# A constant bfloat16 product behind each of the first batch's score products in both cross attentions

### Which function is being tuned?

```python
def _L0_xattn_ref(q, k, v, Wq, bq, Wk, bk, Wv, bv, Wo, bo):
    Q = _split_heads(q @ Wq.T + bq)        # 16 heads of 8
    K = _split_heads(k @ Wk.T + bk)
    V = _split_heads(v @ Wv.T + bv)
    scores = jnp.einsum('bhqd,bhkd->bhqk', Q, K) / SCALE
    m = jax.lax.stop_gradient(jnp.max(scores, axis=-1, keepdims=True))
    exp_scores = jnp.exp(scores - m)
    attn = exp_scores / (jnp.sum(exp_scores, axis=-1, keepdims=True) + 1e-09)
    out = jnp.einsum('bhqk,bhkd->bhqd', attn, V)
    ...
    return out @ Wo.T + bo
```

### What does the change do?

Behind each of the first batch's `natural` steps from the second on (r = 1 to 7), one product of the constant tile is issued into PSUM bank 5: 128 rows, 128 columns of weights, 512 columns moving, bfloat16. Bank 5 has just held the second batch's queries, so TensorE first waits until ScalarE has copied them (`x_qt`). There are 7 such products in each of the two cross attentions, 14 in all.

```diff
                 for r in range(8):
                     natural(0, r)
+                    if r >= 1:
+                        pe.wait_ge(s("x_qt"), 2 * l + 2)
+                        keep_warm(1, 5)
                     if r in (3, 5, 7):
                         max_transpose(0, (r - 3) // 2)
                 max_transpose(0, 3)
```

### What does the profiler show before the change?

One profiled execution on the slowest core, in us unless ns is written; L12 is line 12 of the kernel. 1 busy time (PEld: TensorE's weight loads), 2 busy tenths in 40 slices (PEclk: granted clock), 3 DMA queues, 4 the chain that ended last, 5 costly groups with the idle time before them and its releaser, 6 DMA issues.

```text
span 412.4 us, 5371 instructions
## 1 busy us (share of the span) xinstructions
PE 345.5 (84%) x1984; PEld 213.2 (52%) x1989; DVE 274.1 (66%) x705; ACT 136.9 (33%) x269; POOL 67.2 (16%) x76
## 2 busy tenths in 40 slices
PE   6967887949997799799999889977989976974980
PEld 2655555836563452354478556555455333643880
DVE  4256998697426644769566978978534477576665
ACT  0565671003433345244400171200243501365330
POOL 3402847000002200000000122001200001323100
PEclk9886997559999899999999899995867998587997
DMA  7600000000000000000000300000000000000000
GB/s 272 218 1 2 1 0 2 0 0 0 2 0 26 2 2 0 2 1 1 0 2 2 102 2 2 2 0 2 1 0 2 2 0 0 0 2 1 0 27 25
DMA packets 5068, 7.22 MB, mean 18 GB/s; under 512 B 1331, under 2 KB 3891, under 8 KB 4915
## 3 DMA queue, kind: packets, MB, share of 16 engines
q1 hardware_dynamic: 5043, 6.89, 5.0%
HBM read 6.36 MB, written 0.52 MB: 17 GB/s over the span
## 4 chain that ended last, share of the span: by engine, by line
PE 58%; DVE 26%; ACT 6%; issue 6%; POOL 2%; DMA 1%; POOLq 0%; DVEq 0%; ACTq 0%
PE ps L564 5%; DVE Mx L1247 4%; PE ps L636 4%; PE ps L638 4%; PE ps L661 3%; DVE mxp L1325 3%; PE ps L577 2%; PE ps L888 2%; PE ps L545 2%; ACT bd L962 2%; PE ps L581 2%; DVE fst L1583 2%; DVE st L1192 2%; PE ps L425 2%; PE ps L505 2%
## 5 line engine op out<-in xcount | busy, mean ns | idle before, releaser
L1685 POOL TENSOR_TENSOR rstd<-veps,half 128x4 f32<-128x4 f32 x14 | 14.4, 1030 | 243.0 <-DVE veps L1197 220.4
L1247 DVE TENSOR_REDUCE Mx<-ps 128x4 f32<-128x1024 f32 x32 | 36.9, 1217 | 9.2 <-PE ps L425 9.2
L1325 DVE TENSOR_REDUCE mxp<-ps 128x8 f32<-128x616 f32 x32 | 23.9, 796 | 22.2 <-PE ps L545 22.2
L564 PE MATMUL ps<-Qh_f,Kbd 32*103 32x512 f32 x96 | 27.1, 757 | 1.6 <-ACT mneg L1050 1.6
L425 PE MATMUL ps<-bd,Qp 128*128 128x512 f32 x64 | 23.6, 475 | 4.6 <-ACT Qp L967 3.3
L545 PE MATMUL ps<-Kbd,Qh_f 32*128 32x308 f32 x128 | 23.3, 537 | 0.9 <-DVE mxp L1325 0.9
L860 PE MATMUL ps<-wm_sb,xnT 128*128 128x512 f32 x32 | 20.0, 766 | 4.0 <-ACT big L1153 3.2
L565 PE MATMUL ps<-mneg,indT 32*103 32x512 f32 x48 | 21.3, 977 | 0.0
L1531 DVE TENSOR_TENSOR big<-ps,Wtab 128x512 f32<-128x512 f32 x32 | 19.8, 683 | 1.7 <-PE ps L769 1.6
L1064 ACT ACTIVATE aux<-ps 103x512 f32<-103x512 f32 x32 | 16.8, 599 | 12.4 <-PE ps L565 12.4
L888 PE MATMUL ps<-wm_sb,big 128*128 128x128 f32 x128 | 16.9, 298 | 4.7 <-ACT big L1160 4.7
(11 more groups left out here) (332 smaller groups left out, 744.0 us busy)
## 6 DMA issues: line engine op xcount, KB each, us to landing
wm_sb<-wm_dram SPq DMA_DIRECT2D x1, 1728.0 KB, 7.9
wm_sb<-w_dram SPq DMA_DIRECT2D x2, 512.0 KB, 3.9
cst<-consts_dram SPq DMA_DIRECT2D x1, 640.0 KB, 4.1
x_tm<-x_dram SPq DMA_DIRECT2D x2, 256.0 KB, 3.8
rowsb<-rows_dram SPq DMA_DIRECT2D x1, 512.0 KB, 5.6
wb_sb<-wb_dram SPq DMA_DIRECT2D x1, 512.0 KB
out_dram<-aux SPq DMA_DIRECT2D x2, 256.0 KB, 2.8
wr_sb<-wr_dram SPq DMA_DIRECT2D x1, 320.0 KB, 6.8
```

The source lines that it names most:

```text
L564: mm(ps[0:CW, g, :], Kbd[rows, l, b, cols], QTx[rows, b, :], start=True, stop=False)
L1247: V.tensor_reduce(Mx[:, j, b, 4 * g:4 * g + 4], ps[:, pair:pair + 2, :].rearrange("p v (h n) -> p (v h) n", n=NS), AXX, ALU.max).then_inc( ...
L1325: V.tensor_reduce(mxp[:, b, j, 64 * u:64 * u + 64:HD].rearrange("p (v h) -> p v h", v=2), ps[:, bank:bank + 2, 0:4 * NC].rearrange("p v (h ...
```

### How long did it take before?

| | |
|---|---|
| time, median of 3 runs | 414.66 us (409.2 to 415.63) |
| the profiled execution's own time | 414.23 us |
| its span in the profile | 412.4 us |
| its mean granted TensorE clock | 0.874 of full speed |
| busy: TensorE, VectorE, ScalarE, GpSimd | 84%, 66%, 33%, 16% of the span |
| chain that ended last: TensorE, VectorE, ScalarE | 58%, 26%, 6% of the span |

### What happened to the run time?

The edit saved 0.67% of the run time.

The kernel with the change takes 407.72 us (median of 22 runs, 405.0 to 411.5), the kernel before 411.87 us (median of 22 runs, 408.31 to 418.8). The ratio is 0.9933, with a 95% interval of 0.991 to 0.9957: faster by 0.4 to 0.9%; the medians differ by 4.15 us, 1.0%. The profiled execution of the kernel after took 407.73 us, with a span of 405.9 us and a mean granted clock of 0.923; before it was 412.4 us and 0.874.

The account below looks back on a forecast made before the run. VectorE was taken to bound the maxima, TensorE at a lowered clock the stretch behind. The full 6.1 us of clock gain would give 408.6 us; counting about 4.5 us, with products nearly free, gave 410 us, range 406 to 415 us.

Parts of the forecast that it names:

- The fourteen products cost almost nothing: First batch's maxima: step and product need 0.70 us together, inside VectorE's 0.72 us per maximum, so the products add almost nothing.
- An upper estimate of 6.1 us from the clock: Stretches behind the first batch's maxima: a kept clock gives back 1.3 us in the first pass, 4.8 us in the second.
- I take about 4.5 us of the 6.1: Behind both passes' maxima: only about 4.5 us gained, as TensorE still waits after the last product and may lose its clock.
- The way to the slower side: Maxima: the clock falls anyway or earlier, products delay them, 3.8 us fully exposed, 418.4 us; slower by over 2%: chance 0.03.
- Some executions seem to keep the clock already: Runs before the change: their spread, 409.2 to 415.63 us, is about the second pass's loss, so some seem to lose no clock.

### Why was the prediction right, and which of its terms was mis-sized?

The prediction was 410 us with a range of 406 to 415 us and faster by about 1%; measured were 407.72 us and 0.67% (0.4 to 0.9%) faster. The main cause of the measured gain is TensorE's clock behind the first batch's maxima, above all in the second cross attention: without the products that stretch took 15.57 us at a clock of 0.56, with them 12.06 us at 0.86, and 11.05 us at 1.00 in a kernel that had the products in the second cross attention alone. A second effect took more than half of the clock's gain back: each pass of maxima became 1.5 us longer. That the forecast came out is in part luck: a discount on the gain, made for another reason, stood in for part of this cost. The 410 us were also counted from a median of three runs, 414.66 us, where 22 runs gave 411.87 us.

- **"The fourteen products cost almost nothing": wrong, and the mis-sized term.** I set a step (one call of `natural`) at 0.43 us and a product at 0.27 us, 0.70 us together, just inside VectorE's 0.72 us per maximum. But 0.43 us was the rate of three steps that follow each other; even and odd steps use different halves of TensorE's rows (0 to 63 and 64 to 127) and overlap. A product on all 128 rows between them ends this: in the chain of the kernel after a step holds TensorE for 0.72 us and the product for 0.32 us, 1.04 us. The step alone would still have kept VectorE's pace; the product's time on top of it is what shows. The maxima went from 5.75 to 7.27 us, 1.5 us a pass and 3.0 us in all. Runs that took the cause apart: the same seven products in pairs behind the odd steps, so that half of the steps stay neighbours, 6.00 us; on 32 rows, which leaves the other rows free, 5.75 us; 64 columns in place of 512 on all rows, still 6.21 us at a clock of 0.99. Whether the overlap ends because all rows are taken or because products of 32 and of 128 rows alternate, no run separates.
- **"An upper estimate of 6.1 us from the clock": right in kind and nearly in size.** With the products moved into TensorE's idle time, where they cost the maxima nothing, the two passes (first maximum to the second batch's transposes) took 16.78 and 16.79 us against 17.81 and 21.31 us before: 5.5 us.
- **"I take about 4.5 us of the 6.1": too much by the ratio.** With full clock in both passes the change gives 17.81 + 21.31 - 2 x 18.32 = 2.5 us, close to the measured 0.67% of 411.87 us, 2.8 us; the medians of all runs differ by 4.15 us. The discount was made for the clock falling all the same. That does happen (0.86 behind the second pass of the profiled execution), but the larger debit was the 3.0 us above, which my sum set at nothing.
- **The way to the slower side** put 3.8 us for fully exposed products, should the clock fall. Nearly that much, 3.0 us, was exposed, though at the full clock; it didn't turn the sign because the second pass had more to give back. With the products in the first cross attention alone no gain could be measured (ratio 0.9983, 0.9944 to 1.0022), with them in the second alone the kernel was faster by the ratio (0.9912, 0.986 to 0.9965), though the medians of all runs differ by 1.0 us only.
- **"Some executions seem to keep the clock already": not shown.** In the five passes without products that were profiled the clock behind the maxima was 0.56 to 0.86, never 1.00. How much was lost did vary: the same first pass took 17.8 us in two profiled executions and 21.3 us in a third. The spread of the runs can also come from elsewhere: the stretch ahead of the first pass, which no kernel changes, took 129.3 to 134.2 us in the profiled executions.
- **The profiled span overstates the change.** Between the two profiled executions 6.5 us disappeared, of which the two passes hold 1.5 us. The rest lies where no instruction differs, and outside the two passes the profiled spans of all kernels ranged from 368 to 374 us.

What stays open: with the products in the idle time the kernel took 403.99 us and 404.54 us in two sets of runs (ratios 0.9803 and 0.9816, the weaker bounds 0.9852 and 0.9868), and 403.56 us with them in the second cross attention alone. That is about 7 to 8 us faster, where the two passes account for 5.5 us and the second alone for 4.5 us. It is the same with the products in pairs (404.15 us, about 7 us faster, 4.0 us of it in the passes) and with products of 32 rows (ratio 0.9886, 0.9804 to 0.9968, and no gain in the passes that were profiled). So differences of 2 to 5 us between these kernels have no cause shown here, and the change's own gain is of that size: what the products do is read from the passes, and the time only agrees with it. Behind the second pass the profiled executions took 94.6 to 95.5 us to the end where the clock had fallen to 0.56 to 0.58, and 92.5 to 95.5 us where it had not; this would fit a further gain there, but the ranges overlap and no run tests it.

### What carries over to other kernels?

A product that only keeps the clock belongs where TensorE waits for another engine, not between products that overlap by using different rows: the same seven products cost 1.5 us between the steps, 0.25 us in pairs that left every second step beside its neighbour, and nothing in the wait behind the steps while the clock was up; with them there the kernel was 2% faster in place of 0.7%, of which the passes account for 1.3%. When a filler's price is worked out, take the duration of the neighbours as they run with it, not the rate at which they run back to back. And before a gain of a few us is read off two profiles, look at how far the stretches that weren't touched moved by themselves.

### What did the runs show of the hardware that was not expected?

- Not every added product was followed by a higher clock. Behind seven products of 32 rows and 512 columns it was 0.86 and 0.56 in the two passes, behind seven of 128 rows and 64 columns 0.83 and 0.57 (one profiled execution each), and 0.56 to 0.86 in five passes without any; behind seven or fourteen of 128 rows and 512 columns between the steps it was 1.00 in six of eight profiled passes and 0.86 in two. The Trainium skill, page "TensorE: Matmul & The Clock Gate", Part 1, says that TensorE's default state is the throttled one and that activity releases it; these runs agree in so far as the clock stayed at 1.00 in most passes with added products of 128 rows and 512 columns, and in none without. But in the kernel before the profile shows TensorE busy in all of the 4 us from 310 to 314 us, at a granted clock of 0.50.
- Steps on different rows overlap, and one product across all rows undoes it: 0.43 us a step back to back, 0.72 us with such a product on either side. The same page of the Trainium skill, "Why this matters for your kernels", says that products of few rows in distinct row groups run concurrently; the trace agrees with its 0.43 us a step, and seven added products on 32 rows left the maxima at 5.75 us, as with none.
- The clock can fall in a phase before TensorE reaches its idle time: to a mean of 0.75 within the maxima in one execution. Products placed in the wait behind it then came too late and were no longer free (16.2 us in place of 15.6 us).
